# A decoder layer on one core: summing eight feed-forward factors with adding transfers from the queue of POOL in place of transposes on PE

### Which function is being tuned?

```python
x = layernorm(x + ssm(x))                      # x: (16, 128, 512) f32
x = layernorm(x + cross_attention(x, ctx))     # mask over the 128 memory rows
x = layernorm(x + einsum('btd,rde->bte', x, factors) / sqrt(8) + bias)   # factors: (8, 512, 512)

# ssm: W_dbc -> delta_lo, B, C; delta = softplus(delta_lo @ W_dt.T + b_dt)
# h[l] = exp(delta * A) * h[l-1] + delta * B * x     (512 channels x 16 states, scanned over 128 steps)
# y = sum over states of h * C, + D * x
```

### What was edited?

SP no longer loads blocks. The host lays each factor out as 128 rows of 8 KB, and POOL starts eight transfers of 1 MB into `F_sb`: the first writes, the other seven add to what stands there. Each waits for the one before it. They stand at units 1, 7, ... 43. ScalarE then scales `F_sb` in place, chunk by chunk, at units 49 to 52, and POOL adds the identity at units 51 to 54.

```diff
-def factor_slot(n):
-    return 6 + n * 42 // FP
+def factor_slot(r):
+    return 1 + 6 * r
...
-            def load_factor(n):
-                at_least(sp, fac_added, n - RF + 1)
-                sp.dma_start(fac_in[n % RF], factors[n // RANK, n % RANK, :, :]).then_inc(fac_loaded[n % RF], 16)
...
+            def add_factor(r):
+
+                at_least(pool, fac_added, 16 * r)
+                pool.dma_start(F_sb[:, :, :], factors[r, :, :, :], accum_op=ALU.bypass if r == 0 else ALU.add
+                               ).then_inc(fac_added, 16)
...
-                    if k == factor_slot(RANK * c + RANK - 1) + 3:
+                    if k == factor_slot(RANK) + c + 2:
                         factor_diagonal(c)
+                for r in range(RANK):
+                    if k == factor_slot(r):
+                        add_factor(r)
...
-            def factor_copy(c):
-                act.wait_ge(fac_added, RANK * (c + 1))
-                nc.scalar.activation(F_sb[:, c, :], at_ps[:, :], ACT.Copy, scale=FSCALE).then_inc(fsum_copied, 1)
+            def factor_scale(c):
+                act.wait_ge(fac_added, 16 * RANK)
+                nc.scalar.activation(F_sb[:, c, :], F_sb[:, c, :], ACT.Copy, scale=FSCALE).then_inc(fsum_copied, 1)
...
-                    if k == factor_slot(RANK * c + RANK - 1) + 1:
-                        factor_copy(c)
+                    if k == factor_slot(RANK) + c:
+                        factor_scale(c)
...
-            def add_factor(n):
-
-                c, r = divmod(n, RANK)
-                if n == 0:
-                    pe.wait_ge(dx_ready, 2)
-                if r == 0:
-                    at_least(pe, fsum_copied, c)
-                pe.wait_ge(fac_loaded[n % RF], 16 * (n // RF + 1))
-                for e in range(C):
-                    last = transpose(at_ps[:, e * P:(e + 1) * P], fac_in[n % RF][:, e * P:(e + 1) * P],
-                                     start=r == 0 and e == 0)
-                last.then_inc(fac_added, 1)
...
-                for n in range(FP):
-                    if k == factor_slot(n):
-                        add_factor(n)
...
-    blocks = np.asarray(L0_ffn_factors).reshape(RANK, C, P, C, P).transpose(1, 0, 4, 3, 2)
+    rows = np.asarray(L0_ffn_factors).reshape(RANK, C, P, D).transpose(0, 2, 1, 3)
...
-        "factors": np.ascontiguousarray(blocks.reshape(C, RANK, P, D)),
+        "factors": np.ascontiguousarray(rows),
```

More of the change, by code:

```diff
@@ L40 @@
 RX = 3
-RF = 4
-FP = RANK * C
 def lanes(i):
@@ L176, in decoder_layer @@
         mask_sb = sb("mask_sb", 1, NT * P, dt=U8)
-        fac_in = [flat(delta_sb[:, n, 8:12, :]) for n in range(RF)]
         bx_ps = ps("bx_ps", P, 2, W)
@@ L205, in decoder_layer @@
         xT_loaded, x_loaded, C_loaded = sems("xT_loaded", RX), sems("x_loaded", 2), sems("C_loaded", 2)
-        ctx_loaded, ctxT_loaded, fac_loaded = sems("ctx_loaded", 2), sems("ctxT_loaded", 2), sems("fac_loaded", RF)
+        ctx_loaded, ctxT_loaded = sems("ctx_loaded", 2), sems("ctxT_loaded", 2)
         ct_stored, out_stored = sem("ct_stored"), sems("out_stored", 2)
@@ L280, in _ @@
             load_C(1)
-            for n in range(RF):
-                load_factor(n)
             load_ctxT(0)
@@ L298, in _ @@
                         load_C(i)
-                for n in range(RF, FP):
-                    if k == factor_slot(n - RF) + 1:
-                        load_factor(n)
                 for t in finishing(FINISH["load_ctxT"], k):
```

### What does the profiler show before the change?

One profiled execution on the slowest core, in us unless ns is written; L12 is line 12 of the kernel. 1 busy time (PEld: TensorE's weight loads), 2 busy tenths in 40 slices (PEclk: granted clock), 3 DMA queues, 4 the chain that ended last, 5 costly groups with the idle time before them and its releaser, 6 DMA issues.

```text
span 520.0 us, 8817 instructions
## 1 busy us (share of the span) xinstructions
PE 449.2 (86%) x3264; PEld 371.9 (72%) x3264; DVE 409.1 (79%) x573; ACT 403.1 (78%) x758; POOL 364.8 (70%) x330
## 2 busy tenths in 40 slices
PE   3858798999889989898988989998998999988876
PEld 3848798988677777777677776877777677776532
DVE  4267678798888798888888898888879898998733
ACT  1699999898879787877978787887978796877221
POOL 1166688888768686877769786877869697978311
PEclk9989999999999999999999999999999999999989
DMA  5345649471425151331525132241423121210201
GB/s 189 63 163 183 195 140 248 132 140 49 80 77 104 61 122 61 73 92 43 101 82 103 62 103 81 53 89 64 103 70 94 42 81 42 83 52 29 81 21 40
DMA packets 26268, 47.98 MB, mean 92 GB/s; under 512 B 2865, under 2 KB 3249, under 8 KB 26226
## 3 DMA queue, kind: packets, MB, share of 16 engines
q1 hardware_dynamic: 25282, 46.31, 33.1%
q10 hardware_dynamic: 944, 1.11, 0.6%
HBM read 43.09 MB, written 4.33 MB: 91 GB/s over the span
## 4 chain that ended last, share of the span: by engine, by line
PE 44%; DVE 27%; ACT 19%; issue 8%; DMA 3%; POOLq 0%; POOL 0%; ACTq 0%; DVEq 0%
DVE h_sb L784 18%; PE y_ps L492 9%; PE at_ps L625 8%; PE bx_ps L492 7%; ACT prod_sb L403 7%; ACT a_sb L391 5%; PE pj_ps L593 3%; DVE st_sb L718 3%; PE pj_ps L492 2%; PE at_ps L492 2%; PE pj_ps L502 2%; PE pj_ps L505 2%; PE at_ps L610 2%; PE y_ps L625 2%; DVE o_sb L768 2%
## 5 line engine op out<-in xcount | busy, mean ns | idle before, releaser
L348 POOL TENSOR_TENSOR h_sb<-h_sb,C_sb 128x512 f32<-128x512 f32 x256 | 322.9, 1281 | 69.4 <-DVE h_sb L784 68.9
L784 DVE TENSOR_TENSOR_SCAN h_sb<-a_sb,bx_ps 128x512 f32<-128x512 f32 x256 | 304.3, 1208 | 44.7 <-PE bx_ps L492 39.8
L391 ACT ACTIVATE a_sb<-delta_sb,A_sb 128x508 f32<-128x508 f32 (+3 forms) x304 | 189.2, 641 | 0.0
L403 ACT ACTIVATE prod_sb<-dx_sb,BC_sb 128x512 f32<-128x512 f32 x256 | 180.6, 711 | 2.4 <-PE bx_ps L492 2.0
L492 PE MATMUL bx_ps<-ident_sb,prod_sb 128*128 128x128 f32 x1024 | 157.9, 277 | 14.3 <-DVE h_sb L784 11.0
L492 PEld LDWEIGHTS bx_ps<-ident_sb,prod_sb 128*128 128x128 f32 x1024 | 118.6, 141 | 64.3 <-issue 36.3
L492 PE MATMUL y_ps<-ident_sb,h_sb 128*128 128x128 f32 x1024 | 154.0, 273 | 0.0
L492 PEld LDWEIGHTS y_ps<-ident_sb,h_sb 128*128 128x128 f32 x1024 | 120.7, 141 | 1.1 <-issue 1.1
L327 POOL TENSOR_TENSOR rstd_sb<-ve_sb,mhalf_sb 128x1 f32<-128x1 f32 x48 | 26.3, 549 | 65.6 <-DVE ve_sb L724 65.5
L625 PE MATMUL at_ps<-F_sb,x2T_sb 128*128 128x512 f32 x96 | 49.1, 593 | 0.0
L718 DVE BATCH_NORM_STATS2 st_sb<-at_ps 128x6 f32<-128x512 f32 x24 | 16.8, 699 | 21.8 <-PE at_ps L610 20.8
(11 more groups left out here) (127 smaller groups left out, 431.6 us busy)
## 6 DMA issues: line engine op xcount, KB each, us to landing
C_sb<-c_spread SPq DMA_DIRECT2D x13, 1024.0 KB, 8.8
delta_sb<-in_factors SPq DMA_DIRECT2D x32, 256.0 KB, 3.7
xT_in<-in_xT SPq DMA_DIRECT2D x16, 256.0 KB, 8.7
x_in<-in_x SPq DMA_DIRECT2D x16, 256.0 KB, 3.0
ctxT_in<-in_ctxT SPq DMA_DIRECT2D x14, 256.0 KB, 2.7
ctx_in<-in_ctx SPq DMA_DIRECT2D x14, 256.0 KB, 2.6
out<-o_sb SPq DMA_DIRECT2D x14, 256.0 KB, 2.0
C_sb<-c_spread SPq DMA_DIRECT2D x2, 768.0 KB, 7.3
```

The costliest lines, as they stand in the source:

```text
L348: nc.gpsimd.tensor_tensor(h, h, C_sb[:, v.i % 2, v.n, :], ALU.mult).then_inc(hc_ready, 1)
L391: nc.scalar.activation(a_sb[:, g % RA, 0:n, r, 1:], delta_sb[:, c, lanes(i)[0]:lanes(i)[-1] + 1, 1:], ACT.Exp, scale=A_sb[:, c, s:s + 1]). ...
L403: nc.scalar.activation(prod_sb[:, n % RP, r, :], dx_sb[:, j % IT, :], ACT.Copy, scale=BC_sb[:, j, s:s + 1]).then_inc(prod_ready, 1)
L784: nc.vector.tensor_tensor_scan(h_sb[:, k % RH, :], flat(a_sb[:, v.group % RA, v.n, :, :]), bx_ps[:, k % 2, :], 0.0, ALU.mult, ALU.add).the ...
```

### How fast was the old version?

| | |
|---|---|
| time, median of 3 runs | 523.03 us (521.84 to 523.51) |
| profiled execution | 521.86 us, span 520.0 us, granted clock 0.993 |
| busy, share of the span | PE 86%, VectorE (DVE) 79%, ScalarE (ACT) 78%, POOL 70% |
| transposes into `at_ps` from `delta_sb` (L492) | 132 in all, 20.0 us busy, 274 ns each, 4.3 us idle before them |
| POOL's product with C (L348) | 256, 1281 ns each, 69.4 us idle before them |
| factor loads | 32 of 256 KB, 3.7 us from issue to landing over the kernel |
| DMA | mean 92 GB/s, 47.98 MB |

### What happened to the run time?

Slower: a run takes 2.4% more time than it did.

| | before | after |
|---|---|---|
| time, median | 522.52 us (521.84 to 523.51, 4 runs) | 534.85 us (532.65 to 537.72, 4 runs) |
| profiled execution, span | 521.86, 520.0 us | 537.72, 535.7 us |
| granted clock | 0.993 | 0.968 |

The ratio is 1.0238, 95% interval 1.0183 to 1.0292: slower by 12.3 us. The profiled execution is the slowest of the four.

A forecast was written before the change was run, and what follows sets the result against it. The prediction took ScalarE to set the pace from 60 to 90 us and PE to bind only from 90 to 105 us. It summed 523.0 - 2.5 + 1 + 1 = 522.5 us and predicted 522.4, range 518.5 to 530.5.

The forecast's parts named there:

- The gain: Factor sum: PE binds only from 90 to 105 us, so removing 128 transposes can't gain much over 2.5 us.
- The transfers: Issues on POOL: an adding 1 MB transfer estimated at 7 to 10 us, just inside the step of 9.8 us.
- POOL: POOL may run some units late before PE feels it; its issue work reaching the path costs about 1 us.
- ScalarE: At unit 49 it idles 1 to 4 us for the sum, mostly hidden by VectorE's waiting decays; about 1 remains.
- The stated way to the other side: Adding transfers take 12 us, POOL stands over 2 us in each of seven steps, the kernel ends near 533 us.

### Why was the prediction wrong?

The prediction was 522.4 us, in a range of 518.5 to 530.5 and with no direction held likely. The kernel took 534.85 us against 522.52, 2.4% more (1.8 to 2.9%).

A unit's start below is the start of VectorE's scan of it in the profiled execution.

The main cause is two waits for adding transfers in the program order of engines that the scan needs. POOL stood 4.75 us at unit 37 before it could issue the sixth transfer. PE then stood 5.84 us for POOL's product, and units 36 to 38 took 12.3 us where a kernel with one transfer in place of eight took 3.2. ScalarE stood 9.1 us at unit 49 for the last transfer, and units 50 to 54 took 21.0 us against 9.5. The two extra times, 9.1 and 11.5 us, make 20.6 of the 21.8 us that lie between those two kernels at unit 54. Their medians are 16.0 us apart: the profiled execution of the changed kernel lies 2.9 us above its median, and the part behind its last scan was 3.0 us shorter. With only ScalarE's and POOL's work on the sum moved some five units later, and the first readout not waiting for it, the kernel took 526.7 us. With four transfers in place of eight, which takes POOL's waits away and shortens ScalarE's to 5.1 us, it took 521.4. With both it took 514.4, under the 521.2 of before. These two leave out half of the sum. With all eight transfers, spread to unit 51, and the scaling at units 56 and 57, the kernel took 524.2 us against 521.2. So no kernel with the whole sum was faster than the one before.

Step by step:

- The gain: before 90 us ScalarE was to set the pace, so that work taken off PE there is worth almost nothing, and the gain was to be hardly over 2.5 us. The size was near: with one transfer in place of eight, and the transposes gone, the kernel took 518.9 us against 522.0, 3.1 us less. The place was wrong. Most of the lead, 3.2 us, arises between 57 and 66 us, where PE of the kernel before stood 2.66 us for ScalarE's copy of the first sum and VectorE stood behind it. An engine busy 14.84 of 15 us doesn't show that each engine behind it is served in time. Two readings were also off: the 2.9 us of PE's waits are those for ScalarE's copies alone, 4.3 us with the loads, and a third of the transposes (44 of 128) started after 88 us, not a quarter. Neither changes the sum, which was capped at 2.5 us.
- The transfers: an adding one of 1 MB was to land in 7 to 10 us, just inside the step of 9.8 us. This term was mis-sized. With no large load beside them adding transfers took 8.0 and 8.9 us, and plain writes in their place 5.0 and 5.1. Three of the seven left 1.7 to 3.9 us behind a 1 MB load of C and took 12.8 to 14.9; two more, 8.8 and 9.6 us, met a load of C for 3.6 us. The mean of the seven is 11.0 us. The estimate was one range for all, where the landing time goes with the loads in flight. The Trainium skill (DMA: Bandwidth & Descriptors, "SWDGE vs HWDGE vs iDMA") says that the two kinds of queue feed different internal queues of each DMA engine, which takes them in turn. The 12.8 to 14.9 us of transfers that had such company agree with it. The same page ("Bandwidth", the measured table) has 6.15 us of DMA time for 1 MB from GpSimd's queue; the plain writes here with no large load beside them took 5.0 to 5.7 us from issue to landing, so its figure is too long for this layout and the measured one counts.
- POOL: it was to run some units late before PE feels it, with about 1 us of issue work reaching the path. This step failed, by 9.1 us at one wait. The issues do cost little: with all eight transfers placed where none makes POOL wait after unit 30, the kernel was at unit 50 after 108.8 us, against 108.2 with one transfer. But the slack isn't the same everywhere. POOL's wait of 5.05 us at unit 19 cost nothing that the units show (unit 28 at 76.5 us, and 77.1 with one transfer), where ScalarE was busy 14.97 of 15 us from 60 to 75 us; but it used up POOL's lead. The wait of 4.75 us at unit 37 cost 9.1, because POOL, since its first wait, had only worked off what lay before it: from 69.0 to 87.2 us it paused for nothing but a transfer, 0.5 us.
- ScalarE: it was to stand idle 1 to 4 us for the last transfer, of which VectorE's waiting decays hide most, so that about 1 us remains. This step failed most: units 50 to 54 took 11.5 us more than with one transfer. The wait was 9.1 us, since the transfer left 1.7 us behind a load of C and took 14.9. And nothing was hidden: the softmax of the first row stood behind the scaling on ScalarE, and VectorE stood 8.64 us for it ahead of its next scan. The prediction looked at one thing that VectorE takes from ScalarE, the decays, and not at the whole order of the two programs at units 49 to 54.
- The stated way to the other side, transfers of 12 us and an end near 533 us, was close in its time. Its mechanism, seven waits of 2 us that add up, was not what happened.
- Left out altogether: PE's clock. At each of the two stops it went to its lower level (granted 0.66 over 90 to 105 us and 0.70 over 120 to 135 us): at the first it fell at 91.9 us, while PE stood, and rose at 102.1 us, when PE had been at work since 94.15 us. Eight matmuls of the projection took 1.91 us in place of 1.06, and from the transposes that had waited to the next ones that feed the scan PE took 4.2 us in place of 2.2. So of the 9.1 us that the wait of 4.75 us cost, about 2 are the clock's and 6 are the time that PE stood. In the kernel with the eight placed apart 3.5 us cost 5.6, with a granted clock of 0.90 over 120 to 135 us. The Trainium skill (TensorE: Matmul & The Clock Gate, "Part 1: The HAM clock gate") says that "the default state is throttled, and activity releases the throttle". The trace agrees: the clock was low after 5.84 us in which PE did nothing, and full again after it had worked.

### What carries over to other kernels?

When a chain of transfers is moved onto an engine that also computes, each wait for the one before becomes a wait of the computing. So set each transfer's own landing time, with the loads that run beside it at that moment, against the time to the next issue, and not their average. For a consumer hung on a fixed step, ask what stands behind it in its engine's program and who needs that next. A wait in the loop here cost up to 1.9 times its length (9.1 us for 4.75), while one of 5.05 us where another engine set the pace cost nothing at once, but left no slack for the next.

### What did the runs show of the hardware?

- An adding transfer of 1 MB in DRAM to SBUF took 8.0 to 8.9 us from issue to landing with little beside it, and a plain one from the same queue 5.0 to 5.1 us. The issue took POOL mostly 0.87 us against 0.59.
- An adding transfer that left 0.4 to 3.9 us behind a 1 MB load from another queue took 12.8 to 15.5 us, and one that left 6.0 to 6.3 us behind 10.5 to 11.6, while that load took 10.6 us in the changed kernel and 9.7 in the one before.
- Early on, the changed kernel, without the transposes of the factors, had less of PE's clock: 0.77 over 30 to 45 us and 0.89 over 45 to 60 us, where the kernel before had 0.89 and 1.00. That cost nothing that the scans' starts show (it was 4.7 us ahead at unit 36), and ScalarE was busy 14.97 of the 15 us in both stretches.
- The part behind the last scan took 35.6 us in the changed kernel and 37.1 before (535.7 - 500.1 and 520.0 - 482.9), and 38.6 in the kernel with one transfer, whose work there is the same. The granted clock over 500 to 515 us goes with it, before and with one transfer:

```profile
500.00:515.00 15.00, 11.71 (x33) 5.52 (x33) 5.53 (x18) 3.25 (x6) 2.16 (x4) 0.89 0.06 24
```

```profile
500.00:515.00 15.00, 11.12 (x27) 4.92 (x25) 4.94 (x12) 1.97 (x3) 1.65 (x3) 0.80 0.04 17
```

In the changed kernel it was 1.00 from 400 to 535 us. Such a difference of up to 3 us between executions blurs a comparison of totals, which is why the gains and losses above are read at the starts of the scans.
